# Beginning of the last stage of a two-layer kernel: weight folding beside the last value product, the first turn ahead of the bank clears, another order of rows and gathers

## The chip, the cores and the metric

The kernel runs on one core of a Trainium2 chip. The metric is the device time of one launch in microseconds (us), the median of several runs. The engines are PE (TensorE, matrix products; PEld is its weight load), DVE (VectorE), ACT (ScalarE), POOL (GpSimd) and SP (SyncE, which issues transfers). Each runs its own program in order and waits on semaphores. POOL issues the gathers and the accumulating transfers; SP issues the plain ones.

## The reference, cut to what matters

Two layers act on x of 8 x 1024 rows of 256 numbers. Each adds attention times a gate.

```python
xn = layernorm(x);  s = linear_attention(xn, W)           # layer 0
g = silu(mixture_of_8_experts(xn));  x = x + s * g
xn = layernorm(x)                                          # layer 1
q, k, v = split(xn @ W_qkv)
scores = (q @ k.T) * 256**-0.5     # within blocks of 128 rows, causal
p = exp(scores - max);  p = p / (sum(p) + 1e-6)
s = (p @ v) @ W_out.T + b_out
g = silu(layernorm(xn) * ln_g + ln_b)   # each head would route 8 // 16 = 0 rows to itself
x = x + s * g
```

In layer 0 `linear_attention` gives `q @ KV / (q . k_sum)`; the kernel calls the product `q @ [KV, k_sum]` of a unit the value product. The gate line of layer 1 is the form in which the kernel computes it (a layer norm of `xn`, scaled by `ln_g`, shifted by `ln_b`).

## The kernel before

The work is cut into 32 units of 256 rows (UT = 2 tiles of 128). Three stages follow each other: `first_layer`, `experts`, `second_layer`; each engine's program is simply the three stages' programs one behind the other.

The value products of layer 0 are spread over all stages in the order `ORDER`, numbered p = 0 to 31. The last eight, `END` = 24 to 31, are done at the beginning of `second_layer`. Each takes eight matmuls on PE (`whole_values`, L185) into one of two pairs of banks, two small DVE instructions (`invert_sums`, L191 and L193, called `divisors`) and two ACT instructions that scale the rows into `z.res` (`scale_values`, L199, called `rows`). PE's product p waits until the scaled rows of p - 2 have left the banks.

For each unit n of layer 1 the steps are, with their lines:

- POOL gathers the two tiles of expert rows from DRAM (`gather`, L1830) into one of four slots of `moe`; from unit 4 on it waits until the slot's former rows have been used (`rows_free`). All gathers wait until the experts' stores have landed.
- DVE multiplies them with the scaled rows (`scale_rows`, L1668) and adds x (`sum_x`, L1674). For units 0 to 7 x is loaded ahead by SP (`load`, L1433): four units into `att`, four into `later_x`, which is the space `z.turned` of the turned weights, so that SP waits for `folded_ready` 2 before these. For units 8 to 31 POOL adds x with an accumulating transfer (`add_x`, L1840).
- DVE takes mean and variance (L1686, L1696, L1702 to L1704), POOL the power and the shift (`norm_scale`, L1848 and L1850), ACT applies them (`norm_apply`, L1599).
- PE turns the rows (`turn`, L1474), ACT copies them (L1579), PE makes the query product (L1461) and `v` (L1483), the scores (L1503), and after the softmax the turn of the probabilities (L1493) and the product with v (`attend`, L1514).
- DVE makes the gate (L1710, L1717, L1723), the scores' maximum (`maximum`, L1729), the divisors and the result (L1751, L1757). ACT makes the exponentials (L1612) and the tanh (L1606).

W_q and W_k are folded into one matrix `wqk`, W_v and W_out with the bias into `wvo`: PE does it with `fold` (L1534, L1539), eight matmuls each, and ACT copies the result (`copy_folded`, L1644). The banks into which scores and attention accumulate are cleared once by PE (`clear`, L1543, semaphore `banks_cleared`), since ACT writes the starting values into them.

The order is written out by hand. Each engine runs `step(n, i, _)` for rising n, with the units that it treats offset against n (DVE loads unit n + 6 in step n, POOL gathers n + 8), partly as straight code (units below 8 and the last 8), between them as a loop over eight steps. `DIRECT` = 8 and `NORMED` = 4: for units 0 to 3 DVE takes the statistics right after the sum (`first_rows`, `first_norm`).

Of the kernel before, what the change touches and what calls it, by code (L numbers as in the profile page):

```python
# [1357 lines left out]
def second_layer(nc, z):  # L1358
# [13 lines left out]
    with ExitStack() as ctx:  # L1372
# [80 lines left out]
        def tensor(pe):  # L1453
# [73 lines left out]
            def values(p):  # L1527
                whole_values(nc, pe, z, p, value_banks(p), p - 1 if p > END[1] else p - 2)
# [15 lines left out]

            pe.wait_ge(z.moe_sems["ht_copied"], z.SLOTS // 2)
            values(END[0])
            fold(0, t_ps)
            pe.wait_ge(z.moe_sems["hid_ready"], z.SLOTS // 2)
            fold(1, v_ps)
            clear(a_one[:].rearrange("p t d -> p (t d)"))  # L1550
            pe.wait_ge(z.moe_sems["silu_ready"], z.SLOTS // 2)
            values(END[1])

            pe.wait_ge(g["folded_copied"], 1)
            for t in range(UT):
                nc.tensor.matmul(t_ps[:, KD - 1, t * P:(t + 1) * P], z.ident_b[:], z.ones_b[:], start=(t == 0), stop=True, skip_group_check=True)
            for p in END[2:]:
                values(p)
            pe.wait_ge(g["folded_copied"], 2)
            pe.wait_ge(z.rows_ready, UT * UNITS)  # L1560

            for o in (s2_ps[:, 0], s2_ps[:, 1], pa_ps[:, 1]):
                m = clear(o)
            m.then_inc(g["banks_cleared"], 1)
            run(pe, -1, step, UNITS)

        def scalar(act):
            def copy_q(n, i):
                if there(n):
                    act.wait_ge(g["q_ready"], n + 1)  # L1570
                    nc.scalar.activation(qt[:, i % 2], q_ps[:], ACT.Copy).then_inc(g["q_copied"], 1)

            def copy_turned(n, i):
                if there(n):
                    act.wait_ge(g["t_ready"], n + 1)
                    if there(n, 2):

                        act.wait_ge(g["s_ready"], n - 1)
                    nc.scalar.activation(xt[:, i % 2], t_ps[:], ACT.Copy).then_inc(g["t_copied"], 1)  # L1579

            def copy_probs(n, i):
                if there(n):
                    act.wait_ge(g["pt_ready"], n + 1)
                    if there(n, 2):
                        act.wait_ge(g["att_ready"], n - 1)
                    nc.scalar.activation(prt[:, i % 2], pt_ps[:, 0:UT], ACT.Copy).then_inc(g["pt_copied"], 1)

            def copy_v(n, i):
                if there(n):
                    act.wait_ge(g["v_ready"], n + 1)  # L1590
                    if there(n, 2):
                        act.wait_ge(g["att_ready"], n - 1)
                    nc.scalar.activation(vo[:, i % 2], v_ps[:], ACT.Copy).then_inc(g["v_copied"], 1)

            def norm_apply(n, i):
                if there(n):
                    act.wait_ge(g["shift_ready"], n + 1)
                    for t in range(UT):
                        m = nc.scalar.activation(xn[:, i % SLOTS, t, :].unsqueeze(1), one_tile(n, t), ACT.Identity,  # L1599
                                                 bias=shift[:, i % SLOTS, t:t + 1], scale=rstd[:, i % SLOTS, 0, t:t + 1])  # L1600
                    m.then_inc(g["xn_ready"], 1)

            def tanh(n, i):
                if there(n):
                    act.wait_ge(g["z_ready"], UT * n + UT)
                    nc.scalar.activation(th[:, i % SLOTS], zg[:, i % SLOTS], ACT.Tanh).then_inc(g["z_tanh"], 1)  # L1606

            def exp(n, i):
                if there(n):
                    act.wait_ge(g["top_ready"], n + 1)  # L1610
                    for t in range(UT):
                        nc.scalar.activation(pr[:, i % 2, t, :], s_ps[i % 2][:, t, :], ACT.Exp, bias=ntop[:, i % SLOTS, t:t + 1], scale=-1.0,  # L1612
                                             accum_out=total[:, i % SLOTS, t:t + 1]).then_inc(g["p_ready"], 1)

            def begin_scores(n, i):

                if there(n):
                    nc.scalar.activation(s_ps[i % 2][:, 0:UT], z.causal[:].unsqueeze(1).to_broadcast([P, UT, P]), ACT.Copy).then_inc(g["s_begun"], 1)

            def begin_attend(n, i):  # L1620

                if there(n):
                    if there(n, 2):
                        act.wait_ge(g["gated"], n - 1)
                    nc.scalar.activation(a_ps[i % 2][:], z.eps_bias[:].unsqueeze(1).to_broadcast([P, UT, D]), ACT.Copy).then_inc(g["a_begun"], 1)

            def step(n, i, _):
                copy_q(n, i)
                exp(n - 1, at(i, -1))
                copy_turned(n + 1, at(i, 1))  # L1630
                copy_probs(n - 1, at(i, -1))
                begin_scores(n + 1, at(i, 1))
                copy_v(n, i)
                norm_apply(n + 2, at(i, 2))
                begin_attend(n, i)
                tanh(n, i)

            def rows(p):
                scale_values(nc, act, z, p, value_banks(p))

            def copy_folded(f, dst, o):
                act.wait_ge(g["folded_ready"], f + 1)

                nc.scalar.activation(dst[:], o[:], ACT.Copy, scale=-SCALE if dst is wqk else 1.0).then_inc(g["folded_copied"], 1)  # L1644

            rows(END[0])
            copy_folded(0, wqk, t_ps)
            copy_folded(1, wvo, v_ps)
            for p in END[1:6]:
                rows(p)  # L1650
            step(-2, TURN - 2, 0)
            for p in END[6:]:
                rows(p)
            act.wait_ge(z.set_up, 4)
            act.wait_ge(g["banks_cleared"], 1)
            run(act, -1, step, UNITS)

        def vector(dve):
# [113 lines left out]
            def step(n, i, _):  # L1772

                back, next_one, ahead = (n - 1, at(i, -1)), (n + 1, at(i, 1)), (n + 3, at(i, 3))
                normed = isinstance(n, int) and n + 3 < NORMED
                result(n - 2, at(i, -2))
                if not normed:
                    x1_complete(*ahead)
                if there(n + 9, TURN):
                    index(n + 9, at(i, 9))  # L1780
                if not normed:
                    norm_stats(*ahead)
                    stats_complete(*ahead)
                centre_gate(*next_one)
                if not normed:
                    find_moments(*ahead)
                gate(*back)
                if not normed:
                    prepare_norm(*ahead)
                base_divisor(*back)  # L1790
                scale_gate(*next_one)
                maximum(n, i)
                invert_divisor(*back)
                gate_rows(*back)
                if isinstance(n, int) and n == 2:
                    dve.wait_ge(z.rows_ready, UT * UNITS)
                if isinstance(n, int) and n + 6 < DIRECT:
                    first_rows(n + 6, at(i, 6))
                    if n + 6 < NORMED:
                        first_norm(n + 6, at(i, 6))  # L1800
                else:
                    scale_rows(n + 6, at(i, 6))
# [1 line left out]
            def divisors(p):  # L1804
                invert_sums(nc, dve, z, p, value_banks(p))

            divisors(END[0])
            divisors(END[1])
            divisors(END[2])
            divisors(END[3])  # L1810
            step(-6, TURN - 6, 0)
            divisors(END[4])
            divisors(END[5])
            step(-5, TURN - 5, 0)
            divisors(END[6])
            divisors(END[7])
            run(dve, -4, step, UNITS + 1)

        def gpsimd(pool):
# [32 lines left out]
            def step(n, i, _):  # L1852
                first = isinstance(n, int) and n + 5 < NORMED
                normed = not first and isinstance(n, int) and n + 2 < NORMED
                direct = isinstance(n, int) and n + 5 < DIRECT
                rows_free(n + 8, at(i, 8))
                if not direct:
                    rows_scaled(n + 5, at(i, 5))
                if first:
                    norm_scale(n + 5, at(i, 5))  # L1860
                elif not normed:
                    norm_scale(n + 2, at(i, 2))
                if not direct:
                    add_x(n + 5, at(i, 5))
                gather(n + 8, at(i, 8))

            for stored in z.stored:
                pool.wait_ge(stored, 16 * (z.SLOTS // (2 * len(z.stored))))
# [26 lines left out]
```

## Time and profile before

| what | value |
|---|---|
| median of three runs | 536.98 us (535.69 to 537.85) |
| profiled execution | 538.56 us in all, of it a span of 536.9 us |
| mean granted TensorE clock over the span | 0.992 of full |
| PE busy | 503.0 us (94%) |
| DVE busy | 458.7 us (85%) |
| ACT busy | 392.1 us (73%) |
| POOL busy | 315.3 us (59%) |

The first stage ends near 213 us, the second near 312, the last with the span. The last one starts on PE at 312.55. Times in the views are microseconds from the start of the span; durations of single instructions are given in us in timelines, and matmuls are pipelined, so that the start of the next group tells more than the length of one. In brackets stands the idle time of the engine ahead of the instruction and what ended it.

### The profile page before, as it was taken

How to read it: one execution, taken by the hardware profiler on the slowest of the kernel's cores; microseconds unless marked ns; L12 is line 12 of the kernel's file. 1: busy time of each engine (PE TensorE's matmuls, PEld its weight loads, DVE VectorE, ACT ScalarE, POOL GpSimd, SP SyncE). 2: the span in 40 equal slices, each digit the busy share in tenths (PEclk: the TensorE clock that was granted, in tenths of full speed). 3: DMA queues.
4: the chain of work that ended last, by engine and by line, in shares of the span. 5: the costliest groups of instructions: out<-in, count | busy, mean ns of one | idle time of the engine just before them, and what ended most of it. 6: DMA issues, size and time to landing. Idle time of an engine off the chain costs nothing.

```text
span 536.9 us, 12508 instructions
## 1 busy us (share of the span) xinstructions
PE 503.0 (94%) x3554; PEld 464.4 (87%) x3555; DVE 458.7 (85%) x1475; ACT 392.1 (73%) x891; POOL 315.3 (59%) x395
## 2 busy tenths in 40 slices
PE   1899999999999999898999997899999999999995
PEld 0899999999999998787999985788888888888884
DVE  4698999999999887478787837899999999999985
ACT  3687878787878764476777744678887888779883
POOL 4458876667777876222222026868888888786410
PEclk9999999999999999899999999999999999999999
DMA  8933222222222115556677563235655656555311
GB/s 229 234 97 108 92 94 100 84 79 79 80 81 89 41 70 188 147 168 196 212 249 209 181 213 104 77 98 121 135 129 129 139 122 131 124 145 110 74 59 60
DMA packets 59552, 68.12 MB, mean 127 GB/s; under 512 B 11880, under 2 KB 53744, under 8 KB 59504
## 3 DMA queue, kind: packets, MB, share of 16 engines
q1 hardware_dynamic: 45104, 39.73, 24.4%
q0 software_dynamic: 14400, 27.80, 21.2%
q8 instruction: 24, 0.39, 0.3%
q14 instruction: 24, 0.20, 0.1%
HBM read 40.25 MB, written 27.26 MB: 126 GB/s over the span
## 4 chain that ended last, share of the span: by engine, by line
PE 59%; DVE 20%; issue 8%; POOL 6%; DMA 3%; ACT 3%; DVEq 1%; SPq 0%; POOLq 0%; ACTq 0%
PE gu_ps L1083 5%; PE v_ps L1483 4%; PE q_ps L1461 3%; PE t_ps L1059 3%; PE k_ps L167 3%; PE y_ps L1102 3%; DVE zg L1710 3%; PE k_ps L168 3%; PE tq_ps L167 3%; PE k_ps L169 3%; PE m_ps L167 3%; PE tq_ps L168 3%; PE m_ps L169 2%; PE tq_ps L169 2%; PE tq_ps L394 2%
## 5 line engine op out<-in xcount | busy, mean ns | idle before, releaser
L1830 POOL DMA_INDIRECT four<-expert_rows,gather_u x64 | 69.0, 1078 | 40.7 <-DMA expert_rows<-y 22.3
L914 POOL DMA_INDIRECT sorted_rows<-xn,row_u x64 | 68.0, 1063 | 17.2 <-issue 13.9
L903 POOL TENSOR_TENSOR xn<-xn 128x512 fp32r<-128x512 f32 x32 | 43.3, 1353 | 32.1 <-ACT xn L539 31.9
L1461 PE MATMUL q_ps<-xt,wqk 128*128 128x256 f32 x256 | 61.4, 383 | 0.8 <-ACT xt L1579 0.8
L1483 PE MATMUL v_ps<-wvo,xt 128*128 128x256 f32 x256 | 60.5, 379 | 0.0
L1461 PEld LDWEIGHTS q_ps<-xt,wqk 128*128 128x128 f32 x256 | 49.2, 193 | 7.8 <-ACT xt L1579 1.0
L205 POOL DMA_DIRECT2D four<-sorted_rows x36 | 19.4, 539 | 62.3 <-issue 32.2
L1848 POOL TENSOR_TENSOR rstd<-var_eps,neg_half 128x4 f32<-128x4 f32 x32 | 38.5, 1204 | 20.7 <-DVE var_eps L1704 11.0
L1483 PEld LDWEIGHTS v_ps<-wvo,xt 128*128 128x128 f32 x256 | 46.3, 190 | 5.0
L1599 ACT ACTIVATE xn2nd<-res,shift,rstd 128x256 f32<-128x256 f32 (+1 forms) x64 | 34.9, 594 | 19.3 <-POOL shift L1850 19.2
L1083 PE MATMUL gu_ps<-wgu,xgt 128*128 x288 | 40.2, 283 | 0.0
L529 ACT ACTIVATE xn<-four,shift,rstd 128x255 f32<-128x255 f32 x64 | 34.9, 601 | 5.9 <-POOL shift L897 5.9
L167 PE MATMUL tq_ps<-xt,wq 128*128 128x256 f32 x128 | 39.0, 305 | 0.0
L567 ACT ACTIVATE k<-kf 128x512 fp32r<-128x512 f32 x32 | 20.2, 630 | 25.0 <-DVE kf L681 25.0
L167 PE MATMUL k_ps<-wkg,xt 128*128 128x264 f32 x128 | 38.0, 297 | 0.0
L167 PE MATMUL m_ps<-k,xn 128*128 128x256 f32 x128 | 36.3, 284 | 1.2 <-DVE k L687 1.2
L168 PE MATMUL k_ps<-wkg,xt 128*128 128x264 f32 x128 | 36.8, 287 | 0.0
L169 PE MATMUL k_ps<-wkg,xt 128*128 128x264 f32 x128 | 36.6, 286 | 0.0
L1083 PEld LDWEIGHTS gu_ps<-wgu,xgt 128*128 128x128 f32 x288 | 35.0, 191 | 1.5
L168 PE MATMUL tq_ps<-xt,wq 128*128 128x256 f32 x128 | 36.3, 283 | 0.0
L169 PE MATMUL tq_ps<-xt,wq 128*128 128x256 f32 x128 | 36.2, 283 | 0.0
L169 PE MATMUL m_ps<-k,xn 128*128 128x256 f32 x128 | 36.1, 282 | 0.0
(253 smaller groups left out, 1774.2 us busy)
## 6 DMA issues: line engine op xcount, KB each, us to landing
expert_rows<-y SPq DMA_DIRECT2D x36, 256.0 KB, 2.8
four<-in_L_attn_x SPq DMA_DIRECT2D x32, 256.0 KB, 2.9
out_rows<-att SPq DMA_DIRECT2D x32, 256.0 KB, 2.5
res<-in_L_attn_x POOLq DMA_DIRECT2D x24, 256.0 KB, 4.4
four<-sorted_rows SPq DMA_DIRECT2D x36, 128.0 KB, 2.2
four<-sorted_rows POOLq DMA_DIRECT2D x36, 128.0 KB, 2.6
wdn<-in_L_ffn_wd SPq DMA_DIRECT2D x2, 512.0 KB, 7.2
sorted_rows<-res SPq DMA_DIRECT2D x8, 128.0 KB, 6.1
```

What stands on the lines that cost most here:

```text
L167: nc.tensor.matmul(out, lhs[0], rhs[0], start=first, stop=False, **kw)
L168: nc.tensor.matmul(out, lhs[0], rhs[1], start=False, stop=False, **kw)
L169: return nc.tensor.matmul(out, lhs[1], rhs[0], start=False, stop=last, **kw)
L529: m = nc.scalar.activation(xn[:, i, t, 0:D - 1], xa[:, i % X_SLOTS, t, 0:D - 1], ACT.Identity, bias=shift[:, i % X_SLOTS, t:t + 1], scale= ...
L903: nc.gpsimd.tensor_tensor(xn2[:, s, 1], xn[:, i], xn2[:, s, 0].bitcast(F32), ALU.subtract).then_inc(g["xn_split"], 1)
L914: nc.gpsimd.indirect_dma_start(out=z.sorted_dram.ap(), out_offset=bass.IndirectOffsetOnAxis(ap=row_u[:, i // CU, k:k + 1], axis=0), in_=xn ...
L1083: m = nc.tensor.matmul(gu_ps[:, i % 2, u * 2 * DE:(u + 1) * 2 * DE], xgt[:, i, k, u, :], z.wgu[:, k, bass.ds(e[u], 1), :].rearrange("p a f ...
L1461: m = nc.tensor.matmul(q_ps[:, j, :], wqk[:, k, j * P:(j + 1) * P], xt[:, i % 2, k, :], start=(j == 0 and k == 0), stop=(k == KD - 1), ski ...
L1483: m = nc.tensor.matmul(v_ps[:, t, :], xt[:, i % 2, k, t * P:(t + 1) * P], wvo[:, k, :], start=(t == 0 and k == 0), stop=(k == KD - 1), ski ...
L1599: m = nc.scalar.activation(xn[:, i % SLOTS, t, :].unsqueeze(1), one_tile(n, t), ACT.Identity, bias=shift[:, i % SLOTS, t:t + 1], scale=rst ...
L1830: nc.gpsimd.indirect_dma_start(out=moe[:, i % SLOTS, t, :], out_offset=None, in_=z.expert_dram.ap(), in_offset=bass.IndirectOffsetOnAxis(a ...
L1848: nc.gpsimd.tensor_tensor(rstd[:, i % SLOTS], var_eps[:, i % SLOTS], z.neg_half[:, 0:2 * UT].rearrange("p (a t) -> p a t", a=2), ALU.pow). ...
```

## The change

PE: the eight value products no longer have both foldings after the first. The order was 24, fold 0, fold 1, clear of one bank, 25, ones into `t_ps`, 26 to 31, wait for all rows, clears of three banks, then steps from -1 (whose only part on PE is `turn` of unit 0). It becomes 24, 25 to 30, fold 0, 31, fold 1, ones, `turn` of unit 0, clear of one bank, wait for all rows, clears of three, wait for the second folded copy, then steps from 0.

ACT: the copy of fold 0 goes behind rows 30, followed by the step with the normalised rows of unit 0, rows 31 and the copy of fold 1. The wait for `banks_cleared` moves from ahead of all steps into `begin_scores` of unit 0.

DVE: rows of unit 0 come after the divisors 24 to 28, its statistics after divisor 29, unit 1 after divisor 30. Rows of unit 5 move from the end of step -1 into step 0 behind `maximum` of unit 0.

POOL: in the steps that norm units 0 to 3 the gather of unit n + 8 goes ahead of the norm instead of behind it.

```diff
             values(END[0])
+            pe.wait_ge(z.moe_sems["silu_ready"], z.SLOTS // 2)
+            for p in END[1:-1]:
+                values(p)
             fold(0, t_ps)
+            values(END[-1])
             pe.wait_ge(z.moe_sems["hid_ready"], z.SLOTS // 2)
             fold(1, v_ps)
-            clear(a_one[:].rearrange("p t d -> p (t d)"))
-            pe.wait_ge(z.moe_sems["silu_ready"], z.SLOTS // 2)
-            values(END[1])
-
             pe.wait_ge(g["folded_copied"], 1)
             for t in range(UT):
                 nc.tensor.matmul(t_ps[:, KD - 1, t * P:(t + 1) * P], z.ident_b[:], z.ones_b[:], start=(t == 0), stop=True, skip_group_check=True)
-            for p in END[2:]:
-                values(p)
-            pe.wait_ge(g["folded_copied"], 2)
+            turn(0, 0)
+            clear(a_one[:].rearrange("p t d -> p (t d)"))
             pe.wait_ge(z.rows_ready, UT * UNITS)
-
             for o in (s2_ps[:, 0], s2_ps[:, 1], pa_ps[:, 1]):
                 m = clear(o)
             m.then_inc(g["banks_cleared"], 1)
-            run(pe, -1, step, UNITS)
+            pe.wait_ge(g["folded_copied"], 2)
+            run(pe, 0, step, UNITS)
...
             def begin_scores(n, i):
 
                 if there(n):
+                    if isinstance(n, int) and n == 0:
+                        act.wait_ge(g["banks_cleared"], 1)
...
-            rows(END[0])
+            for p in END[:-1]:
+                rows(p)
             copy_folded(0, wqk, t_ps)
+            step(-2, TURN - 2, 0)
+            rows(END[-1])
             copy_folded(1, wvo, v_ps)
-            for p in END[1:6]:
-                rows(p)
-            step(-2, TURN - 2, 0)
-            for p in END[6:]:
-                rows(p)
             act.wait_ge(z.set_up, 4)
-            act.wait_ge(g["banks_cleared"], 1)
             run(act, -1, step, UNITS)
...
                 maximum(n, i)
+                if isinstance(n, int) and n == 0:
+                    first_rows(n + 5, at(i, 5))
                 invert_divisor(*back)
                 gate_rows(*back)
...
                 if isinstance(n, int) and n + 6 < DIRECT:
-                    first_rows(n + 6, at(i, 6))
+                    if n != -1:
+                        first_rows(n + 6, at(i, 6))
...
-            divisors(END[0])
-            divisors(END[1])
-            divisors(END[2])
-            divisors(END[3])
-            step(-6, TURN - 6, 0)
-            divisors(END[4])
+            for p in END[:5]:
+                divisors(p)
+            first_rows(0, 0)
             divisors(END[5])
+            first_norm(0, 0)
+            divisors(END[6])
             step(-5, TURN - 5, 0)
-            divisors(END[6])
             divisors(END[7])
...
                 if first:
+                    gather(n + 8, at(i, 8))
                     norm_scale(n + 5, at(i, 5))
...
-                gather(n + 8, at(i, 8))
+                if not first:
+                    gather(n + 8, at(i, 8))
```

## Rows read from the trace of the kernel before

**Rows 1.** Windows: from:to, length, then PE PEld DVE ACT POOL busy, clock, DMA.
```profile
349.00:350.00 1.00, 1.00 (x4) 0.82 (x3) 1.00 (x6) 1.00 (x2) 0.70 (x2) 0.50 0.48 127
360.00:487.00 127.00, 125.67 (x719) 108.23 (x717) 124.62 (x423) 104.65 (x273) 104.34 (x105) 1.00 0.59 129
466.00:529.00 63.00, 62.64 (x361) 55.25 (x362) 57.78 (x185) 52.54 (x140) 30.03 (x33) 1.00 0.40 92
```

**Rows 2.** The chain that ended last, 322 to 352: start us, us, what.
```profile
328.70 1.34 POOL four L1830
...
330.35 0.35 POOL four L1830
...
334.98 0.35 POOL four L1830
...
343.27 2.81 DMA four<-expert_rows,gather_u
346.10 0.70 DVE res L1668
```

**Rows 3.** Timeline of POOL, 314 to 360: start, us, instruction, idle before.
```profile
317.19 1.02 POOL L1830 DMA_INDIRECT four<-expert_rows,gather_u  x1 [22.25 <-DMA expert_rows<-y]
318.52 0.97 POOL L1830 DMA_INDIRECT four<-expert_rows,gather_u  x1 [0.30 <-issue]
...
327.23 1.04 POOL L1848 TENSOR_TENSOR rstd<-var_eps,neg_half 128x4 f32<-128x4 f32 x1 [2.75 <-DVE var_eps L1704]
...
339.23 0.96 POOL L1830 DMA_INDIRECT four<-expert_rows,gather_u  x1 [0.30 <-issue]
...
359.85 1.29 POOL L1848 TENSOR_TENSOR rstd<-var_eps,neg_half 128x4 f32<-128x4 f32 x1 [3.44 <-DVE res L1668]
```

**Rows 4.** Timeline of DVE, 312 to 346.
```profile
313.38 0.69 DVE L1290 SCALAR_TENSOR_TENSOR y<-th,y_ps 128x512 f32<-128x512 f32 x1 [0.57 <-ACT th L1221]
...
324.27 0.67 DVE L1668 TENSOR_TENSOR res<-four,res 128x512 f32<-128x512 f32 x1
...
335.16 0.68 DVE L1668 TENSOR_TENSOR res<-four,res 128x512 f32<-128x512 f32 x1
...
337.89 0.74 DVE L1668 TENSOR_TENSOR res<-four,res 128x512 f32<-128x512 f32 x1
...
342.05 0.69 DVE L1668 TENSOR_TENSOR res<-four,res 128x512 f32<-128x512 f32 x1 [1.04 <-DMA four<-expert_rows,gather_u]
...
345.04 0.42 DVE L1729 TENSOR_REDUCE ntop<-s_ps 128x2 f32<-128x256 f32 x1
```

**Rows 5.** Timeline of PE, 312 to 347: value product 24, folds, two waits.
```profile
312.55 1.91 PE L185 MATMUL s_ps<-kvf,res 128*128 128x258 f32 x8
314.29 1.89 PE L1534 MATMUL t_ps<-wdn 128*128 128x256 f32 x8
316.02 1.89 PE L1534 MATMUL v_ps<-wdn 128*128 128x256 f32 x8
...
328.36 1.98 PE L185 MATMUL s_ps<-kvf,res 128*128 128x258 f32 x8 [0.92 <-ACT res L199]
...
346.35 0.44 PE L1493 MATMUL pa_ps<-ident,pr 128*128 128x128 f32 x2 [1.89 <-ACT pr L1612]
```

**Rows 6.** Transfers: SP's later x loads, eight x landings, gather 0, longest plain load.
```profile
318.37 2.09 SPq L1433 DMA_DIRECT2D wdn<-in_L_attn_x  x4
...
DMA to landing us min/median/max: 2.8/4.0/5.0
...
DMA to landing us min/median/max: 4.4/4.6/4.7
...
wdn<-in_L_ffn_wd SPq DMA_DIRECT2D x2, 512.0 KB, 7.2
```

**Rows 7.** Timeline of PE, 395 to 540: its last two waits for normalised rows.
```profile
447.70 0.66 PE L1474 MATMUL t_ps<-ident,xn2nd 128*128 128x128 f32 x4 [0.38 <-ACT xn2nd L1599]
...
466.36 0.66 PE L1474 MATMUL t_ps<-ident,xn2nd 128*128 128x128 f32 x4 [0.57 <-ACT xn2nd L1599]
```

## Prediction

> **What bounds the kernel now.** I read the busy time by stage first, to see which stage has an engine without slack, then the chain of work that ended last, then the timeline of each engine around the start of the last stage. Times are microseconds from the start of the profiled span.
>
> From 360 to 487 the last stage runs one unit (256 token rows) in about 5.97 us. PE, DVE and POOL are all nearly full there [rows 1]: of 127 us PE is busy 125.67, DVE 124.62 and POOL 104.34, and the rest of POOL is issue time between its DMAs. PE's few waits are for normalised rows, so it is somewhat ahead; DVE's idle 2.4 us are pieces of 0.1 to 0.3 between its own instructions, and it sets the pace. Near the end PE waits once more, 0.57 us at 466.36 for normalised rows, and after that it is busy 62.64 of 63 [rows 7, 1]. That wait goes back through ACT and POOL to DVE's rows. So the end follows DVE: what DVE reaches earlier when it leaves the start-up of the stage, the end should have too.
>
> The reader is therefore to find what sets DVE's time at the door of the steady part. The chain [rows 2] gives it: from 327 to 346 it runs through POOL (power for unit 0, gather of unit 3, power 1, gather 4, power 2, gather 5, power 3, gather 6), then 2.81 us of transfer, then DVE's product for unit 6 at 346.10. DVE itself waited twice for gathers, 1.04 us before unit 5 at 342.05 [rows 4] and 0.64 us before unit 6. POOL stands still for 2.75 us ahead of the first power [rows 3], because in its program gather 3 stands behind the norm of unit 0. PE, which isn't on this chain, has gaps of 0.92 and 1.89 us among others [rows 5], and after the last of them its granted clock is 0.50, the 1.2 GHz level, around 349 [rows 1]. That cost is real on PE and irrelevant to DVE as long as PE stays ahead.
>
> **POOL: gathers ahead of norms in the first four turns.** Nothing is added or removed; eight instructions (four pairs of gathers) change places with eight (power and shift of four units). Gather 3 now fills the idle 2.75 us: POOL is through with the first six gathers at 324.48, and 0.30 later it issues the next pair: the first of a pair takes 1.02 where DVE is idle (317.19) and 1.34 where DVE works (328.70), the second 0.95, with 0.30 between [rows 2, 3]. It ends at 327.05 to 327.4. The first power was at 327.23, so I leave it where it was, with 0.2 either way. Gather 4 waits for DVE's product of unit 0 (slot reuse), 5 for unit 1, 6 for unit 2; by the working below these are done 5 to 7 us ahead. From there POOL alternates power, shift and a pair of gathers exactly as before, but each pair is that of the next unit. The second half of gather 6 is issued where that of gather 5 was, 339.23 instead of 343.27, and with 2.82 us to landing (339.23 to 342.05) its rows are there at 342.05 instead of 346.10. That is **4.05 us**.
> What is queued behind the moved gathers are the powers. They keep their old times, so ACT's normalised rows 0 to 3 are no earlier and no later. Power 4 comes after gathers 7, 8 and 9, some 3 us earlier than before; power 5, which waited 3.44 us for DVE's product 8 [rows 3], has slack for all of the gain.
> A row bears on whether gather 3 is cheap beside DVE: 1.02 against 1.34 for the same instruction [rows 2, 3]. If each of its two DMAs had to wait out one whole DVE product, 0.67 [rows 4], the first power would come at 328.4, and the gain would be 2.9. The Trainium skill (SBUF — State Buffer, section SBUF: two separate sides) has such a rule: VectorE and GpSimd share a port pair under an exclusive lock, and the loser blocks fully. The trace agrees in direction, with 0.32 us an instruction, half of what that would cost.
>
> **DVE: divisors first, unit 0 between them, product 5 behind the maximum of unit 0.** Again only order. In the old order the divisor of value product 28 waits behind the whole block of unit 0 (324.27 to 327.0 [rows 4]), and through ACT this makes PE's 0.92 gap. New order, from PE's value products every 1.74 us (312.55 to 314.29) with the two foldings (1.73 each, 314.29 to 316.02 [rows 5]) taken away ahead of them: products 25 to 30 run from 314.3 to 324.8, so divisor 28 is done at 321.9. Gather 0 landed at 318.52 + 4.7 = 323.2 in the crowded stretch [rows 3, 6]; at the 2.81 of rows 2 it would be 321.3. I keep 323.2, the measured value; the early end would move DVE by 1.3. Then: product and sum of unit 0, 1.42, to 324.6; divisor 29, 0.35, to 325.0; its norm, 1.4, to 326.4 (ahead of 327.2, so POOL isn't held); divisor 30, to 326.8; unit 1, 2.73 (335.16 to 337.89 [rows 4]), to 329.5; divisor 31, to 329.9; units 2 and 3, to 335.4; rows of unit 4, 1.46, to 336.8; the gate's first half for unit 0, 1.65 (345.04 − 342.05 less the 1.34 of product and sum [rows 4]), to 338.5; for unit 1, to 340.15; maximum of unit 0, 0.35, to 340.5 instead of 345.4 [rows 4]; unit 5, 1.4, to **341.9**. DVE would thus be ready for product 6 at 341.9 and its rows are there at 342.05. Two separate workings agree within 0.2, so neither hides much of the other: if POOL were faster, DVE itself would allow only 0.15 more (1.5 with the early landing).
> The gather of unit 9 waits for product 5, which has a later place in the program and ends at 341.2; POOL wants it only after gathers 7 and 8, near 347.
>
> **PE: foldings and first turn.** The sum of PE's work is unchanged. The old order used folding 0 and 1 (3.5 us and the bias) to cover the wait for the last SiLU; in the new one value product 25 asks for it at 314.29 and it ended at 314.07 [rows 4]. Cover lost: 0.2 to spare, and a delay would be paid one for one by PE only. Product 26 needs ACT's scaled rows 24, ready 1.4 us after product 24's end, inside the 1.74 of product 25: no gap, and the same holds for each next one. PE then runs folding 0 to 326.5, product 31 to 328.3, folding 1 to 330.5, turn 0 to 331.0, the clears, and the first query product at about 331.9. It loses about 0.7 waiting for normalised rows 1, whose shift stays at 333.1. Scores 0 end near 337.5, before DVE's maximum wants them (340.15). The exponentials end at 341.5, so PE's gap of 1.89 at 346.35 [rows 5] shrinks to under 0.5. PE is then 4.9 us ahead of its old time, and about 1 more if the low clock doesn't come (at 349 it began 4 matmuls in a microsecond, in the loop 719 in 127 [rows 1]): 5.9. PE gets more than DVE, and gives the surplus back in waits for rows 4 and 5.
>
> **ACT: scale 0 to 6, fold copy 0, norm 0, scale 7, fold copy 1; the bank wait behind turned copy 0.** Queued behind that wait are norm 1 and the query copy 0. It is over at 331.8, when the clears are done, and norm 1's shift isn't ready before 333.1, so it costs nothing; if the clears came over 1.3 us later it would cost what exceeds that, and PE has the slack.
>
> **SP: the second four loads of x, an effect that the edit doesn't name.** SP's program is unchanged, but it waits for both foldings before it loads units 4 to 7 into the space that they read. These four loads move from 318.37 [rows 6] to about 330.5. The eight loads landed within 2.8 to 5.0 us [rows 6]. Unit 4's sum wants its load at 336.1; it lands at 333.3 to 335.5. Not on the path, with 0.6 to 2.8 us to spare. They now share the engines with gathers 4 and 5: at the 4.7 that gather 0 took, gather 4 (second half at 330.35) lands at 335.1 and gather 5 (334.98) at 339.7 [rows 2], wanted at 335.4 and 340.5. Gather 6 is issued when they are over.
>
> **Sum.** 346.10 − 342.05 = 4.05 at DVE's product 6; 0 from the steady part; 0 from the tail. Own time of the profiled execution (span 536.9, 538.56 in all): 534.5. It lies 1.58 above the median of the three runs, 536.98, so as median 532.9. Own range with the early landing of gather 0, POOL's 0.2 either way and 0.75 of jitter in the loop: 531.6 to 534.0.
>
> **Rivals.**
> PE sets the end after all: then its 5.9 us count and the time is 531.1. For it: no PE idle from 466 to 529. Against: PE still waits for rows at 466.36, and DVE never waits in between. 0.07.
> The late x loads hold DVE: the longest landing of a plain load on the page is 7.2 us [rows 6]; issued at 330.5 it comes at 337.7, 1.6 after it is wanted, product 6 is at 343.5 and the gain 2.6: 534.4. 0.10.
> The steady part gives some back. PE's waits at 447.70 and 466.36 are three units apart and 18.66 us, 0.75 above three times 5.97 [rows 7], and POOL is on the chain between them. In the new phase between POOL and DVE this may come twice more: 1.5 lost, 534.4. It may also not come at all: 532.2. 0.13 for the loss.
> Every gather beside DVE waits out whole DVE products, as in the bound above: gain 2.9, 534.1. For it: 1.34 against 1.02. Against: that row is the longest but one of its kind before 346. 0.08. (It is the port rule that is named above.)
> Slower: load 4 is so late that DVE's product 6 comes after 346.10. From the landing to product 6 are 5.8 us of DVE work, so the point is 340.3, 9.8 us after the issue; at 12 us the time is 539.2, and over 0.5% slower from 12.5. It would need twice the longest of these loads. 0.04.
> The forecast itself: 0.58.
>
> **How the numbers follow.** 532.9 is the likeliest. A measurement of this kernel can tell about 0.5%, 2.7 us, from no change, so faster means under 534.3. Forecast, PE's case and the lock make 0.73 for that; the x loads and the lost phase are just within 0.5%, 0.23; slower 0.04. The range takes in PE's case and both partial ones with 0.4 below and 0.8 above for runs that differ: 530.7 to 535.2. It leaves out the slower case and the outer parts of the others.
>
> **What would show it.** POOL: gather 3 right behind gather 2, and the first power at 327.0 to 327.5. DVE: maximum of unit 0 near 340.2, ahead of product 5; product 6 at 341.9 to 342.3, either with a short wait for its gather or none. PE: no gap before value product 29, first query product near 332, no gap over 1 us at the first probabilities and perhaps no stretch at the 1.2 GHz level. SP: four x loads near 330.5, landing by 335.5. After 347, rows as before but 4 us earlier. I am wrong if the distance from product 6 to the end grows over the 190.8 us of before, or if DVE shows a wait on unit 4's sum.

## The result and the profile after

| | median us | ratio to before, 95% interval |
|---|---|---|
| before | 536.62 | |
| changed | 534.16 | 0.9953 [0.9933, 0.9974] |
| changed, second series | 533.95 | 0.995 [0.9926, 0.9975] |

The change gains 2.5 us (0.5%), between 1.4 and 3.6. The forecast was 4.05 us and a median of 532.9, in a range of 530.7 to 535.2. In the profiled execution the span falls from 536.9 to 533.3, but 0.53 of that lies ahead of the change: the last stage's first value product starts at 312.02 instead of 312.55. In all profiled executions below this start lies anywhere from 309.04 to 312.88, in code that no kernel here alters, so single spans can't be compared to a microsecond. I therefore use two distances: from the start of value product 24 on PE to the start of DVE's product of unit 6 (before: 346.10 − 312.55 = 33.55), and from there to the end of the span (before: 190.8).

Timeline of POOL after, to be held against [rows 3]:

```profile
316.66 1.02 POOL L1829 DMA_INDIRECT four<-expert_rows,gather_u  x1 [22.10 <-DMA expert_rows<-y]
...
324.26 0.94 POOL L1829 DMA_INDIRECT four<-expert_rows,gather_u  x1 [0.30 <-issue]
325.51 1.41 POOL L1829 DMA_INDIRECT four<-expert_rows,gather_u  x1 [0.30 <-issue]
326.95 1.05 POOL L1847 TENSOR_TENSOR rstd<-var_eps,neg_half 128x4 f32<-128x4 f32 x1
328.08 0.19 POOL L1849 TENSOR_TENSOR shift<-neg_mean,rstd 128x2 f32<-128x2 f32 x1
328.79 1.02 POOL L1829 DMA_INDIRECT four<-expert_rows,gather_u  x1 [0.52 <-issue]
...
333.29 1.01 POOL L1829 DMA_INDIRECT four<-expert_rows,gather_u  x1 [0.51 <-issue]
...
337.82 1.26 POOL L1829 DMA_INDIRECT four<-expert_rows,gather_u  x1 [0.44 <-DVE gather_u L1660]
339.76 0.99 POOL L1829 DMA_INDIRECT four<-expert_rows,gather_u  x1 [0.68 <-issue]
```

The idle 2.75 us are gone and gather 3 (324.26, 325.51) fills them; the power is at 326.95. New are the gaps ahead of gathers 4, 5 and 6, 0.52, 0.51 and 0.44 where they were 0.15 to 0.16, and 0.68 inside gather 6 where it was 0.30. Ahead of gather 6 the view names a DVE instruction (L1660) as what ended the gap. The profile infers this from the order of events, and here it misleads: that instruction, at 337.23, writes the index of unit 9. The index of gather 6 was written at 238 us, and its slot was free after DVE's product of unit 2 at 328.18. So its two waits were fulfilled long before, like those of gathers 4 and 5.

Timeline of DVE after, for [rows 4]:

```profile
321.22 0.67 DVE L1666 TENSOR_TENSOR res<-four,res 128x512 f32<-128x512 f32 x1
...
334.24 0.69 DVE L1666 TENSOR_TENSOR res<-four,res 128x512 f32<-128x512 f32 x1 [0.52 <-DMA four<-expert_rows,gather_u]
...
338.90 0.41 DVE L1727 TENSOR_REDUCE ntop<-s_ps 128x2 f32<-128x256 f32 x1
339.23 0.68 DVE L1666 TENSOR_TENSOR res<-four,res 128x512 f32<-128x512 f32 x1
...
342.55 0.69 DVE L1666 TENSOR_TENSOR res<-four,res 128x512 f32<-128x512 f32 x1 [1.92 <-DMA four<-expert_rows,gather_u]
```

Product 6 is at 342.55 after a wait of 1.92: distance 30.53. From there to the end are 533.3 − 342.55 = 190.75. So 3.02 us were gained at the start of the stage and none lost later.

Timeline of PE after, for [rows 5, 7], then windows for [rows 1]:

```profile
331.42 1.97 PE L1461 MATMUL q_ps<-xt,wqk 128*128 128x256 f32 x8
333.95 0.66 PE L1474 MATMUL t_ps<-ident,xn2nd 128*128 128x128 f32 x4 [0.57 <-ACT xn2nd L1598]
...
348.65 0.44 PE L1493 MATMUL pa_ps<-ident,pr 128*128 128x128 f32 x2 [1.64 <-ACT pr L1611]
...
354.28 0.66 PE L1474 MATMUL t_ps<-ident,xn2nd 128*128 128x128 f32 x4 [1.71 <-ACT xn2nd L1598]
...
462.77 0.66 PE L1474 MATMUL t_ps<-ident,xn2nd 128*128 128x128 f32 x4 [0.57 <-ACT xn2nd L1598]
```
```profile
347.00:360.00 13.00, 9.65 (x56) 8.35 (x56) 12.82 (x43) 9.29 (x25) 10.41 (x12) 1.00 0.35 102
360.00:487.00 127.00, 125.82 (x719) 108.48 (x719) 124.57 (x423) 104.45 (x274) 104.29 (x105) 1.00 0.60 131
```

The two gaps of [rows 5] (0.92 and 1.89) are gone. Two later ones came, 1.64 for the probabilities of unit 1 and 1.71 for the rows of unit 4, in which PE gives back its lead, and the granted clock stays at 1.00. The last wait has the same 0.57 as before, 3.59 earlier, of which 0.53 lies ahead of the change.

### The profile page after: what moved, and what is told of

Read it like the earlier page. It is cut to its first block, busy times and chain, and to the rows that moved or that the text cites. A ratio compares the mean times of both kernels' runs of the same rounds, so it can differ in the third digit from the quotient of the medians.

```text
span 533.3 us, 12507 instructions
## 1 busy us (share of the span) xinstructions
PE 501.1 (94%) x3554; PEld 463.1 (87%) x3555; DVE 458.8 (86%) x1475; ACT 392.2 (74%) x891; POOL 315.6 (59%) x395
## 4 chain that ended last, share of the span: by engine, by line
PE 57%; DVE 20%; issue 8%; POOL 6%; DMA 4%; ACT 3%; DVEq 1%; SPq 0%; POOLq 0%; ACTq 0%
PE gu_ps L1083 5%; PE v_ps L1483 4%; PE q_ps L1461 3%; PE t_ps L1059 3%; DVE zg L1708 3%; PE k_ps L167 3%; PE y_ps L1102 3%; PE k_ps L168 3%; PE tq_ps L167 3%; PE k_ps L169 3%; PE m_ps L167 3%; PE tq_ps L168 3%; PE tq_ps L169 3%; PE m_ps L169 3%; PE tq_ps L394 3%
## 5 line engine op out<-in xcount | busy, mean ns | idle before, releaser
L1829 POOL DMA_INDIRECT four<-expert_rows,gather_u x64 | 70.2, 1097 | 42.3 <-DMA expert_rows<-y 22.1
L903 POOL TENSOR_TENSOR xn<-xn 128x512 fp32r<-128x512 f32 x32 | 43.2, 1352 | 32.2 <-ACT xn L539 31.9
```

Source lines behind the costliest of these rows:

```text
L903: nc.gpsimd.tensor_tensor(xn2[:, s, 1], xn[:, i], xn2[:, s, 0].bitcast(F32), ALU.subtract).then_inc(g["xn_split"], 1)
L1829: nc.gpsimd.indirect_dma_start(out=moe[:, i % SLOTS, t, :], out_offset=None, in_=z.expert_dram.ap(), in_offset=bass.IndirectOffsetOnAxis(a ...
```

## The experiments

Distances in us, from one profile each; the ratio is to the kernel before on the same chip. The runs came in four series: the kernel before had a median of 536.62 beside changed, 538.08 beside waits_ahead, waits_doubled, pool_only and no_pool, 537.01 beside changed_again, gather6_ahead, dve_old and pe_old, and 536.51 beside pe_more, row5_back and x_later. So medians are compared by their ratios. Two profiles of the changed kernel differ by 0.18 in the first distance; smaller differences tell nothing.

| kernel | 24 to product 6 | product 6 to end | median us | ratio |
|---|---|---|---|---|
| before | 33.55 | 190.80 | 536.62 | |
| changed | 30.53 | 190.75 | 534.16 | 0.9953 [0.9933, 0.9974] |
| changed_again | 30.71 | 190.67 | 533.95 | 0.995 [0.9926, 0.9975] |
| waits_ahead | 29.62 | 190.75 | 532.79 | 0.9915 [0.9888, 0.9941] |
| waits_doubled | 31.06 | 192.13 | 535.74, one run | |
| pool_only | 31.64 | 190.78 | 535.55 | 0.9966 [0.9941, 0.9991] |
| no_pool | 30.01 | 190.75 | 533.40 | 0.9938 [0.9907, 0.9969] |
| dve_old | 32.19 | 190.72 | 534.69 | 0.995 [0.9931, 0.997] |
| pe_old | 32.80 | 190.78 | 535.56 | 0.9981 [0.9965, 0.9997] |
| pe_more | 30.53 | 190.71 | 533.76 | 0.9942 [0.9918, 0.9966] |
| row5_back | 30.30 | 190.72 | 535.56, one run | |
| x_later | 30.46 | 190.70 | 531.81, one run | |
| gather6_ahead | 28.55 | 190.66 | 532.93 | 0.9929 [0.9909, 0.995] |

The second distance is the same within 0.15 in all but one (waits_doubled). The first varies by 5. In the other twelve, whatever moves product 6 moves the end by the same amount.

**Where the missing microsecond is: waits_ahead.**

```diff
-                rows_free(n + 8, at(i, 8))
+                if not isinstance(n, int) or n < -5 or n > -1:
+                    rows_free(n + 8, at(i, 8))
...
                 if first:
+                    if n == -5:
+                        rows_free(n + 8, at(i, 8))
                     gather(n + 8, at(i, 8))
+                    rows_free(n + 9, at(i, 9))
                     norm_scale(n + 5, at(i, 5))
```

> The changed kernel, but POOL asks for the free slot and the index of gather 4 (5, 6, 7) before the power of unit 0 (1, 2, 3) and no longer between the shift and the gather. Distances are from the start of value product 24 on PE to DVE's product of unit 6: 33.55 us before, 30.53 changed. Theory: the 1.0 us that the change falls short of the forecast are these waits; they stood under a running gather before the change and behind a shift of 0.19 us after it, where the gap grew from 0.16 to 0.5. Then the gap ahead of gathers 4 to 6 goes back to about 0.15, powers 1 to 3 come 0.35, 0.7 and 1.0 earlier, and product 6 stands at 29.5 to 29.8; the time falls by 0.7 to 1.0 us against the changed kernel. Rival: the gap comes from DVE's use of a port beside POOL, not from the waits; then gap and distance stay (0.5, 30.5).

POOL's timeline in it:

```profile
326.06 1.05 POOL L1847 TENSOR_TENSOR rstd<-var_eps,neg_half 128x4 f32<-128x4 f32 x1
327.19 0.19 POOL L1849 TENSOR_TENSOR shift<-neg_mean,rstd 128x2 f32<-128x2 f32 x1
327.54 1.31 POOL L1829 DMA_INDIRECT four<-expert_rows,gather_u  x1 [0.16 <-issue]
...
337.66 1.29 POOL L1829 DMA_INDIRECT four<-expert_rows,gather_u  x1 [0.30 <-issue]
```

The gaps are 0.16 again, the one inside gather 6 is 0.30, and the distance is 29.62, as the theory had it. DVE isn't what makes the gap ahead of gather 4: in both kernels the shift starts 16.06 us after value product 24 and DVE's product of unit 2 16.16 us after it, and only the place of the waits differs. Step by step, with the forecast's times beside them:

| us after value product 24 | forecast | changed | waits_ahead |
|---|---|---|---|
| power 0 | 14.68 | 14.93 | 14.93 |
| power 1 | 18.78 | 19.06 | 19.01 |
| power 2 | 23.41 | 23.75 | 23.20 |
| second half of gather 6 | 26.68 | 27.74 | 26.53 |
| DVE's product 6 | 29.50 | 30.53 | 29.62 |

Powers 1 to 3 were expected 0.35, 0.7 and 1.0 earlier; they came 0.05, 0.55 and 0.91 earlier. At gather 4 the saved gap is lost again, because its first half then takes 1.31 instead of 1.02. The gain arises at gathers 5 and 6. The ratio to before is lower too (0.9915 against 0.9953), but the intervals overlap: the run times alone don't tell the two kernels apart, the profiles do.

**The same waits twice: waits_doubled.**

```diff
                 if first:
+                    rows_free(n + 8, at(i, 8))
                     gather(n + 8, at(i, 8))
```

> The changed kernel with the two waits of each of gathers 3 to 6 written twice. Theory that the waits themselves cost time behind the shift: gap ahead of the gather 0.5 to 0.85, product 6 at 31.5. If what costs is only that the gather waits on a semaphore of another engine at all, the second, already fulfilled pair adds nothing: 30.5.

```profile
327.68 1.02 POOL L1829 DMA_INDIRECT four<-expert_rows,gather_u  x1 [0.60 <-DVE res L1666]
```

Neither number came: the gap grows by 0.08, not by 0.35 or 0, and the distance by 0.5. Of this the later issue of gather 6's second half is only 0.13 (27.87 against 27.74 after value product 24); the rest is that this instruction took 1.36 instead of 0.99. So most of the 0.35 is paid once for waiting there at all, as far as one profile shows. Its end is also 1.4 us later than in the others, with a last PE wait of 1.01 where the others have 0.57; the loop's code is the same, and why it slips there is open.

**What each part is worth: pool_only, no_pool, dve_old, pe_old.** The first is the kernel before with POOL's lines of the diff, the second the changed kernel without them.

```diff
                 if first:
+                    gather(n + 8, at(i, 8))
                     norm_scale(n + 5, at(i, 5))
...
-                gather(n + 8, at(i, 8))
+                if not first:
+                    gather(n + 8, at(i, 8))
```

> The kernel before with POOL's part of the change alone (gathers ahead of the norms of units 0 to 3). Theory (the end follows DVE's product 6, which has two limits, POOL's gather 6 and DVE's own order): the wait of 1.04 us before product 5 and of 0.64 before product 6 go, the rest is DVE's old order; distance 33.55 - 1.7 = 31.9, time 1.7 us under before. Rival (all of the gain is POOL's, since POOL was on the chain): distance as in the changed kernel, 30.5, time 3 under before.

> The changed kernel with POOL's old order (norm ahead of gather). Theory: unit 0's statistics are there 12.2 us after value product 24, before POOL would need them, so power 0 starts near 12.35 instead of 14.68 and the old chain follows it unchanged: product 6 at 33.55 - 2.35 = 31.2, so POOL's part is worth only about 0.7 on top of the others and the time is 0.7 over the changed kernel. Rival (POOL's new order makes the gain, as the forecast's sum had it): product 6 near 33.5, time as before.

pool_only: 31.64, no wait of DVE for gathers 5 and 6 left; near the theory's 31.9 and not the rival's 30.5. Alone, POOL's part brings 1.9. no_pool came out below either expectation: 30.01. Its POOL timeline, then DVE's product 4:

```profile
322.69 1.04 POOL L1847 TENSOR_TENSOR rstd<-var_eps,neg_half 128x4 f32<-128x4 f32 x1 [0.51 <-DVE var_eps L1702]
...
324.53 1.02 POOL L1829 DMA_INDIRECT four<-expert_rows,gather_u  x1 [0.15 <-issue]
...
326.84 1.15 POOL L1847 TENSOR_TENSOR rstd<-var_eps,neg_half 128x4 f32<-128x4 f32 x1
...
337.42 0.97 POOL L1829 DMA_INDIRECT four<-expert_rows,gather_u  x1 [0.30 <-issue]
```
```profile
333.95 0.69 DVE L1666 TENSOR_TENSOR res<-four,res 128x512 f32<-128x512 f32 x1 [2.02 <-DMA four<-expert_rows,gather_u]
```

Unit 0's statistics are there so early that the power waits only 0.51 and starts 12.45 after value product 24, 2.2 sooner than before. The waits lie under gathers again (0.15), and the four powers and the first halves of gathers 3 to 6 take 1.01 to 1.15 each, where before they took 1.01 to 1.51; they now meet other instructions of DVE. From the first power to the second half of gather 6 it takes 14.7 us, before 16.0. DVE doesn't wait for gather 6 here, but 2.02 us for gather 4, which landed 4.20 us after its issue beside the x loads. So in the changed kernel, on top of the other parts, POOL's reorder costs 0.5 as it is written, and brings 0.4 with its waits placed as in waits_ahead (29.62). Both figures come from single profiles; the run times don't tell these kernels apart (ratios 0.9938, 0.9953 and 0.9915 with overlapping intervals).

pe_old is the changed kernel with the diff's lines of PE and ACT undone, dve_old the changed kernel with the old order of divisors and units 0 and 1:

```diff
-            for p in END[:5]:
-                divisors(p)
-            first_rows(0, 0)
+            divisors(END[0])
+            divisors(END[1])
+            divisors(END[2])
+            divisors(END[3])
+            step(-6, TURN - 6, 0)
+            divisors(END[4])
             divisors(END[5])
-            first_norm(0, 0)
+            step(-5, TURN - 5, 0)
             divisors(END[6])
-            step(-5, TURN - 5, 0)
             divisors(END[7])
```

> The changed kernel with DVE's old order of the eight divisors and units 0 and 1 (product 5 stays behind the maximum). Theory: divisor 28 waits for unit 0 again, PE's value product 30 stands still for 2.4 us (start 12.9 instead of 10.5 after value product 24), the first query product comes near 22 instead of 19.4 and product 6 would be ready near 30.5, where its gather is anyway: 30.5 to 30.8, so DVE's part is worth nothing as long as gather 6 is late. Rival (each part brings its share): 31.5 or more.

> The changed kernel with PE's and ACT's old order (both foldings ahead of value products 25 to 31, clears before the first turn). Theory: divisor 28 comes near 13 instead of 9.1, so product 0 at 13.5 and power 0 at 16.8 instead of 14.9; gather 6 lands near 32.6 and product 6 stands at 32.4 to 32.8, a gain over before of 0.9 only; PE's order is what lets DVE's and POOL's count. Rival (PE isn't on the chain, so its part is worth nothing): 30.5.

pe_old: 32.80, as expected (32.4 to 32.8). Power 0 starts at 16.66 (expected 16.8): PE is not on the chain in the changed kernel, and yet without its new order DVE gets its divisors late. dve_old: 32.19, the rival's number (31.5 or more). I had left out what PE's stall does to its clock. PE's timeline, DVE's last divisor and a window of PE:

```profile
325.63 2.75 PE L185 MATMUL s_ps<-kvf,res 128*128 128x258 f32 x8 [2.32 <-ACT res L199]
328.18 2.85 PE L1534 MATMUL t_ps<-wdn 128*128 128x256 f32 x8
330.86 1.91 PE L185 MATMUL pa_ps<-kvf,res 128*128 128x258 f32 x8
```
```profile
332.81 0.16 DVE L191 TENSOR_SCALAR zsum<-pa_ps 128x2 f32<-128x2 f32 x1 [4.03 <-PE pa_ps L185]
```
```profile
328.00:329.00 1.00, 1.00 (x3) 0.76 (x3) 0.32 (x2) 0.18 (x1) 0.92 (x2) 0.50 0.39 115
```

The stall of 2.32 is as worked out. After it the granted clock is 0.50, the 1.2 GHz level, and the two groups of eight take 2.55 and 2.68 instead of 1.74. The last divisor, and with it units 2 to 6, comes 1.75 later than the stall alone would make it. Product 6 has no wait for its gather. Here PE's clock is on the path.

**PE, DVE's product 5 and the x loads: pe_more, row5_back, x_later.**

```diff
-            clear(a_one[:].rearrange("p t d -> p (t d)"))
+            for _ in range(16):
+                clear(a_one[:].rearrange("p t d -> p (t d)"))
```

> The changed kernel with 15 further clears of the one bank (0.22 us each, 3.3 us of PE work that changes nothing in the result) ahead of the bank clears. Theory (the end follows DVE's product 6, which waits for gather 6): the first query product comes 3.3 later, scores 0 end near 27.9 us after value product 24 instead of 25.1, DVE's maximum 1.1 later, inside the 1.9 that DVE waits for gather 6 anyway: product 6 stays at 30.5 to 30.8 and the end 190.7 after it. Rival (PE sets the end, so that the 3 us that PE got are the gain): product 6 to the end grows by about 3 and the time is that of before.

30.53, to the digit the changed kernel, and 190.71, with DVE's wait before product 6 down from 1.92 to 1.30. The first query product comes 3.1 us later (22.49 instead of 19.40 after value product 24), and it costs nothing: PE doesn't set the end.

row5_back puts unit 5's product back to its old place, step -1:

```diff
-                if isinstance(n, int) and n == 0:
-                    first_rows(n + 5, at(i, 5))
...
-                    if n != -1:
-                        first_rows(n + 6, at(i, 6))
+                    first_rows(n + 6, at(i, 6))
```

> The changed kernel with the rows of unit 5 back in front of the gates and the maximum of unit 0. Gather 5 lands near 25.4 us after value product 24, so DVE waits for it there 0.1 to 0.3 and the maximum comes at 28.4 instead of 26.9; DVE would be ready for product 6 at 28.9, its gather is there at 30.5. Theory: product 6 at 30.5 to 30.8, nothing changes at the end; PE stands about 1.5 longer before the probabilities. Rival (the earlier maximum is what brings the gain): product 6 or the distance to the end later by 1.5.

30.30 and 190.72, 0.2 under the expected 30.5 to 30.8, and no later: that part of the change brings nothing as long as gather 6 is late, as the theory says.

```diff
                 sp.wait_ge(x_loaded[n % SLOTS], LOADED + 16)
+                sp.wait_ge(moe_loaded[0], SCATTERED + 2 * 16 * UT)
```

> The changed kernel, in which SP loads x of units 4 to 7 only once gather 4 has landed. Theory: gather 4, which took 4.1 us from its issue to landing beside these loads, takes 2.8 to 3.1 without them and product 4's wait of 0.5 to 0.7 goes; instead the sum of unit 4 waits for its load, issued near 21 and landed near 24, so the maximum and product 5 come about 1.1 later than 26.9 and 27.2; product 6 still waits for gather 6, 30.5 to 31.0 (gather 5 may now be the one that shares with the loads). Rival: gathers take 4.1 there for another reason; then gather 4's time stays.

The chain of waits in the changed kernel has the first line below, gather 4 beside the x loads. In x_later the landing of the gathers issued from 325 to 334 (gather 4 among them) has a maximum of 2.8:

```profile
330.11 4.11 DMA four<-expert_rows,gather_u
```
```profile
DMA to landing us min/median/max: 2.8/2.8/2.8
```

Product 4's wait is gone, product 5 comes 0.9 later, product 6 is where it was (30.46). So 1.3 us of gather 4's time are the loads beside it. This run also answers the profile's own chain of the changed kernel, which leads from gather 4's landing through DVE to gather 6 by way of the wrongly named wait at 337.82: without gather 4's delay product 6 comes no sooner.

**A better version: gather6_ahead.** It is waits_ahead with gather 6 ahead of power 2 and gather 7 ahead of power 3:

```diff
-                    gather(n + 8, at(i, 8))
-                    rows_free(n + 9, at(i, 9))
+                    for m in {-3: (5, 6), -2: (7,)}.get(n, (n + 8,)):
+                        gather(m, m % TURN)
+                        if 3 <= m < 7:
+                            rows_free(m + 1, (m + 1) % TURN)
...
-                if not first:
+                if not first and not (isinstance(n, int) and n == -1):
```

> The kernel with the early waits on POOL, and besides gather 6 ahead of power 2 and gather 7 ahead of power 3. Theory: in it product 6 stood at 29.62 us after value product 24, 0.95 of that a wait for gather 6, so DVE's own order ends at 28.7; one power less in front of gather 6 takes 1.4 off POOL's side, so DVE's limit holds: product 6 at 28.6 to 28.8, its wait gone or under 0.2, end 190.75 later; the time 0.9 under the kernel with early waits alone, 1.8 under the changed one. Rival: the later power 2 (by 2.4 us) makes PE late, its scores of unit 1 hold DVE's maximum and the distance from product 6 to the end grows by about what was gained; then the total stays.

28.55 and 190.66: in the profile product 6 comes 5.0 us sooner than before and 2.0 sooner than in the changed kernel, with no wait of DVE for gather 6. PE stands 2.21 us for the rows of unit 2, and the distance to the end doesn't grow. By the run times it is faster than before (ratio 0.9929, interval 0.9909 to 0.995). They don't tell it from the changed kernel on the same chip (0.995) nor from waits_ahead (0.9915), against which the profiles show 1.07 us: the intervals overlap.

## Why the prediction came out as it did

The theory of the sum held: the end follows DVE's product 6 at a fixed 190.7 (forecast 190.8), PE had slack (pe_more), and nothing was lost in the loop or the tail. The forecast of the gain was 4.05, the profiles show 3.02 and 2.84, the medians 2.5.

**The step that failed** is in POOL's part: "From there POOL alternates power, shift and a pair of gathers exactly as before". The instructions do, their waits don't. In the old order the two waits of the next gather stood ahead of a power and under a running gather; in the new one they stand between a shift of 0.19 us and the gather. The gaps ahead of gathers 4, 5 and 6 grow by 0.37, 0.35 and 0.28 and the one inside gather 6 by 0.38, 1.38 in all. The instructions between them are 0.5 shorter in sum than before (the shift of unit 1 took 0.65 and now 0.19), so from the first power to the second half of gather 6 it takes 12.81 us where the forecast had 12.00. The other term is ahead of the first power: the second half of gather 3 took 1.41, not 0.95, and the power came 0.25 later, just over the 0.2 allowed. Together this is the missing microsecond: product 6 at 30.53 instead of 342.05 − 312.55 = 29.50. waits_ahead gives 0.91 of it back. That its 29.62 is so near the forecast is partly chance: from the first power to the second half of gather 6 it takes 11.60, 0.4 less than forecast, but that half takes 1.29 and its rows land 3.09 after its start instead of 2.82.

**What the sum put down to POOL's reorder isn't its doing.** The 4.05 were counted as POOL's. no_pool shows that PE's, ACT's and DVE's new order alone bring 3.5: they move unit 0's power ahead by 2.2 us, and that closes POOL's idle 2.75 without any reorder on POOL. My DVE working had unit 0's statistics at 326.4, ahead of the old power at 327.23, and I didn't price what that brings by itself.

**DVE.** The order was right, one term too long: gather 0 was taken to land 4.7 after its issue, since it had done so beside the second four x loads [rows 6]. These had left, as the SP paragraph itself says. dve_old, whose DVE waits for it, shows 2.8. So DVE was ready for product 6 at 28.6 after value product 24 and not at 29.35; the prediction's own alternative, 1.3 earlier, gives 28.05, and the 0.52 that DVE waited for gather 4 makes up the difference. This was hidden by its 1.92 us wait for gather 6; that my two workings met within 0.2 was chance.

**PE and ACT.** First query product at 331.42 (forecast 331.9), wait for rows 1 of 0.57 (0.7), no gap before value product 29 or the first probabilities, and no stretch at the 1.2 GHz level at the start of the stage. ACT waited 0.21 for the banks, which cost nothing. Of the waits in which PE returns its lead the 1.71 for the rows of unit 4 was foreseen, without a size; the 1.64 for the probabilities of unit 1 was not, the forecast had rows 4 and 5.

**SP.** The loads went at 330.05 (forecast 330.5), and unit 4's sum didn't wait. Their neighbour did: gather 4 landed after 4.11 us and held product 4 by 0.52, since DVE was earlier than forecast. In the changed kernel it didn't matter, since gather 6 was later still. In no_pool it is on the path, as DVE's 2.02 us wait for gather 4 shows; no_pool with the later loads was not run.

**The rivals.** PE's case fell with pe_more; no load of x held DVE, and the slower case didn't happen. The loss of phase in the loop didn't happen in either profile of the changed kernel. "Every gather beside DVE waits out whole DVE products" has the measured gain in its number, 2.9, but not in its mechanism: it needs the first power at 328.4 − 312.55 = 15.85, and it came at 14.93. Something of it is true: the second half of gather 3 took 1.41 instead of 0.95, and powers 1 and 2 took 1.42 and 1.26 against 1.15 and 1.05 in no_pool. The Trainium skill (SBUF — State Buffer, SBUF: two separate sides) has the loser of the shared port pair blocked fully while the other's instruction runs. The additions of 0.2 to 0.5 are below a whole DVE product of 0.67 each time; a block that begins in the middle of a DVE instruction would give such numbers too, so these runs agree with the rule without showing it.

## What to carry to other kernels

When instructions of one queue change places, move their waits in the account as well: here a fulfilled wait cost nothing under a long instruction (gap 0.16) and showed behind a short one (gap 0.52). When an engine's idle gap closes, ask which of the edits closes it, and test the others without it. And compare a fixed pair of marks inside the profile, not whole spans, where the part ahead of the change varies by more than the effect.

## What the runs showed of the hardware that was not expected

- POOL: the gap from the shift to an indirect DMA was 0.15 with the waits further ahead and 0.52 with two fulfilled waits in between; a second fulfilled pair added 0.08. Behind a longer shift (0.65 in pool_only, 0.67 in dve_old) the gap was 0.16, as if the work of waiting ran beside it. Inside gather 6 the gap was 0.62 to 0.76 in all nine kernels that have the waits behind the shift, and 0.30 in waits_ahead, no_pool and gather6_ahead; gathers 4 and 5 have 0.30 throughout. Why is open.
- PE's clock after a gap: it fell to 0.50, the 1.2 GHz level, after gaps of 1.89 (before), 2.32 (dve_old) and 2.74 (pe_old), and stayed at 1.00 after 1.81, 2.14 and 2.21 (changed_again, waits_doubled, gather6_ahead). The length of the gap alone doesn't tell.
- An indirect gather of 128 KB landed 2.7 to 3.2 us after the start of its issue without plain loads beside it; beside four plain loads of 256 KB gather 4 took 4.11 in the changed kernel and gather 0 up to 4.7 in the kernel before. The length of the issuing instruction counts in it: gather 6 landed 1.8 us after that instruction ended in before, changed, waits_ahead and waits_doubled, where it took 1.05, 0.99, 1.29 and 1.36.
